# Expert results added to the residual rows in DRAM by accumulating scatters, in place of gathers in the final stage

## The chip, the cores and the metric

The kernel runs on one core of a Trainium2 chip. The metric is the device time of one execution in microseconds (us), the median over several executions. TensorE (PE in the profile), the vector engine (DVE), the scalar engine (ACT), GpSimd (POOL) and the sync engine (SP, here only a queue that issues DMAs) run side by side and are ordered by semaphores.

## What is computed

32 sequences of 64 tokens with 128 features each (2048 tokens) go through two transformer-like layers: an autocorrelation attention, a mixture of experts, a masked cross-attention, and a sum of adapters. The part that matters here is the mixture and what follows it:

```python
# x: residual after the first attention, xt: its layer norm, 2048 rows of 128
scores = softmax(xt @ wg)                      # 8 experts
gvals, gidx = top_k(scores, 2)                 # two experts for each token
gvals = gvals / clip(gvals.sum(-1), EPS)
cap = 512                                      # rows that an expert takes
...                                            # place of each pick in its expert, dropped from 512 on
h = gelu(disp @ w1 + b1)                       # 8 experts, 512 rows, 128 -> 512
y = h @ w2 + b2                                # 512 -> 128
x = x + sum over the two picks of gval * y[expert, place]
x = x + cross_attention(layernorm(x), ctx, ctx, mask, ...)   # with a layer norm inside
x = x + adapters(layernorm(x))
```

## The kernel before

**Layout.** A tile is 128 tokens (one for each partition) by 128 features; there are 16 tiles, worked on in 8 groups of two. `x1_all` holds the residual rows after the first attention, all 16 tiles, in SBUF. Loops are software pipelines: `step(j, k)` does stage 0 of group j, stage 1 of group j-1 and so on, and `on(k, lag)` says whether a stage takes part in step k.

**First stage (to about 82 us).** The attention. For each group the vector engine writes the normalised rows to `xh2_g`, and SP stores them to the DRAM tensor `expert_rows_in` (L446; row 0 of it is zeros).

**Routing (about 82 to 104 us).** The vector engine picks the two experts of each token (`hot`, one-hot), forms the gates (`gate`, L1244), the position of each pick in its expert (`pos`), and from it `place`, `chunk` and `from_slot` (the slot of a pick among 8 x 512). One-hot rows `hot_place` are built on the vector engine (L1282) and on GpSimd (L518), and TensorE turns them into `row_of`: for each of 32 chunks (4 for each expert) and each partition, the row of `expert_rows_in` that goes there. An unused place has row 0.

**Experts (about 104 to 177 us).** GpSimd issues 4 indirect gathers (128 rows of 512 bytes each) for each expert into `xr_g`, which has two halves, so that it runs at most two experts ahead (L530). TensorE transposes the rows (L932), multiplies by `w1` (L941), ACT applies gelu (L685), TensorE multiplies by `w2` into `bank[6]` (L951), and the vector engine adds `b2` into `y_g` (`expert_out`, L1328). SP stores `y_g` to the DRAM tensor `expert_rows_out` (L451). TensorE may write `bank[6]` for the next expert once `y_g` is written.

**Final stage (from about 177 us).** GpSimd waits until all 8 stores have landed and then gathers for each tile the two results of each token from `expert_rows_out` into `y_all` (L541, 32 indirect DMAs of 128 rows): 10 of them first, then 4 in each pipeline step, behind that step's power function `rstd3` (L556). The vector engine adds gate times result to `x1_all` (L1346 and L1358, 32 instructions). A step then runs: statistics of the three layer norms (L1386, L1389, L1395) and their sum `ve3` (L1404), the power on GpSimd (L556), `nmr3` (L1367), and in the next steps the normalised rows on ACT (L702), transpose, query (L1026), scores (L979), scaled scores `sc_g` (L1378), row maximum `nmax` (L1398), exponentials (L735), transpose (L988), product with the values (L1004), the offset matmuls (L1037), `x_all` (L1372), the adapter product (L1030), and the store of the output (L456). TensorE's order within a step is written out by hand: scores of one group, transpose of the exponentials of another, and so on. In the final stage each engine walks the same sequence of steps, and each waits for others inside a step.

```python
for t in range(PER * k + AHEAD, min(PER * k + AHEAD + PER, TILES)):
    gather(t)            # end of GpSimd's step k, AHEAD = 5; gather issues two indirect DMAs
```

## Time and profile before

| | us |
|---|---|
| median of 3 runs | 260.72 |
| lowest and highest | 259.1, 260.87 |
| span of the profiled execution | 256.1 |

| engine | busy us | share of the span |
|---|---|---|
| PE | 197.2 | 77% |
| DVE | 139.7 | 55% |
| ACT | 118.7 | 46% |
| POOL | 111.0 | 43% |

The span reaches from the first to the last instruction of one profiled execution; the timed runs hold some us around it. A share of busy time is an average over stages with different limits, so the stages are read one by one. L12 is line 12 of the kernel. "Landing" is the time from the start of a DMA's issue to its completion. PEclk is the clock granted to TensorE, as a share of 2.4 GHz.

### The profile page before, as it was taken

The numbers are of one execution on the slowest core, as the hardware profiler recorded it, in microseconds if no ns is written. First come the engines' busy times: TensorE is split into PE (matmuls) and PEld (weight loads), VectorE is DVE, ScalarE is ACT, GpSimd is POOL, SyncE is SP. The second block draws the span as 40 slices with busy tenths as digits, with TensorE's granted clock in tenths as the row PEclk, the third lists the DMA queues.
The fourth block names the chain that finished last, engine by engine and source line by source line (L and its number), as shares of the span: only waits on it lengthen the run. The fifth ranks groups of instructions, "written<-read, shape, count | busy, mean of one in ns | idle before, by whom it ended". The sixth has DMA issues, their size and how long they took to land.

```text
span 256.1 us, 4381 instructions
## 1 busy us (share of the span) xinstructions
PE 197.2 (77%) x1177; PEld 151.3 (59%) x1177; DVE 139.7 (55%) x602; ACT 118.7 (46%) x297; POOL 111.0 (43%) x129
## 2 busy tenths in 40 slices
PE   7668799999785983849999999995004585789873
PEld 2468699888564862734677776675002363566652
DVE  3687688887974788780111011111044578898760
ACT  2566787775312351334333455433002444688742
POOL 7168411011121029787655442000678788842320
PEclk9997999999996597576999999999655559999999
DMA  7869960000001000011312222111111111210011
GB/s 226 240 170 333 303 234 24 20 20 20 20 22 44 0 3 3 20 42 45 95 46 72 72 72 72 41 41 41 34 56 44 51 44 41 63 41 22 23 42 41
DMA packets 19547, 18.21 MB, mean 71 GB/s; under 512 B 2444, under 2 KB 15946, under 8 KB 19402
## 3 DMA queue, kind: packets, MB, share of 16 engines
q1 hardware_dynamic: 17080, 13.27, 17.2%
q0 software_dynamic: 2432, 4.73, 6.5%
q8 instruction: 7, 0.11, 0.2%
q14 instruction: 10, 0.08, 0.1%
q10 hardware_dynamic: 18, 0.00, 0.0%
HBM read 13.81 MB, written 4.19 MB: 70 GB/s over the span
## 4 chain that ended last, share of the span: by engine, by line
PE 35%; issue 23%; POOL 20%; DVE 7%; DMA 4%; SPq 4%; ACT 3%; DVEq 2%; POOLq 0%; ACTq 0%
PE bank L941 12%; PE bank L951 11%; POOL y_all L541 8%; POOL h_g L518 3%; POOL rstd L556 2%; PE bank L932 2%; POOL xr_g L530 2%; PE bank L1026 1%; DMA xr_g<-expert_rows_in,row_of 1%; PE bank L979 1%; SPq L422 1%; PE bank L996 1%; POOL rstd L499 1%; POOL a_rows L509 1%; ACT xh_g L702 1%
## 5 line engine op out<-in xcount | busy, mean ns | idle before, releaser
L541 POOL DMA_INDIRECT y_all<-expert_rows_out,from_slot x32 | 30.8, 963 | 33.2 <-DMA expert_rows_out<-y_g 24.5
L530 POOL DMA_INDIRECT xr_g<-expert_rows_in,row_of x32 | 33.4, 1045 | 19.3 <-PE bank L932 9.9
L685 ACT ACTIVATE h_g<-bank,cols 128x512 f32<-128x512 f32 x32 | 22.0, 688 | 33.6 <-PE bank L941 33.6
L941 PE MATMUL bank<-xrT_g,w_g 128*128 128x512 f32 x64 | 31.1, 632 | 0.9 <-ACT xrT_g L678 0.9
L951 PE MATMUL bank<-w_all,h_g 128*128 (+1 forms) x256 | 29.9, 275 | 0.0
L951 PEld LDWEIGHTS bank<-w_all,h_g 128*128 128x128 f32 x256 | 29.3, 192 | 0.5 <-issue 0.5
L499 POOL TENSOR_TENSOR rstd<-ve,cst 128x2 f32<-128x2 f32 x8 | 5.6, 699 | 42.2 <-DVE ve L1195 42.2
L1328 DVE TENSOR_TENSOR y_g<-bank,b_b 128x512 f32<-128x512 f32 x8 | 5.5, 692 | 31.7 <-PE bank L951 31.7
L702 ACT ACTIVATE xh_g<-x_all,nmr,rstd 128x128 f32<-128x128 f32 (+1 forms) x32 | 13.5, 482 | 19.4 <-DVE nmr L1367 19.4
L941 PEld LDWEIGHTS bank<-xrT_g,w_g 128*128 128x128 f32 x64 | 12.4, 205 | 14.1 <-issue 13.9
L556 POOL TENSOR_TENSOR rstd<-ve,cst 128x2 f32<-128x2 f32 (+2 forms) x12 | 12.4, 1034 | 17.4 <-DVE ve L1404 17.3
L1013 PE MATMUL bank<-cst,xh_g 128*128 128x128 f32 x16 | 3.9, 337 | 19.6 <-ACT xh_g L702 19.6
L1296 DVE COPY w_g<-w_all 128x512 f32 (+1 forms) x8 | 3.4, 426 | 21.8 <-PE bank L941 21.8
L518 POOL TENSOR_SCALAR h_g<-count,place 128x128 bf16<-128x128 bf16 x11 | 8.6, 799 | 15.1 <-DVE place L1267 15.1
L1346 DVE SCALAR_TENSOR_TENSOR x_all<-y_all,gate,x_all 128x128 f32<-128x128 f32 x16 | 5.6, 357 | 16.4 <-DMA y_all<-expert_rows_out,from_slot 16.3
L1013 PEld LDWEIGHTS bank<-cst,xh_g 128*128 128x128 f32 x16 | 2.2, 168 | 20.3 <-issue 18.3
L658 ACT ACTIVATE vw_all<-bank 128x256 f32<-128x256 f32 x8 | 3.1, 384 | 16.7 <-PE bank L897 16.7
L580 ACT ACTIVATE xh_g<-x_all,nmr,rstd 128x128 f32<-128x128 f32 (+1 forms) x16 | 6.9, 483 | 4.8 <-DVE nmr L1076 4.8
L895 PEld LDWEIGHTS bank<-wo,vT_g 128*128 128x128 f32 x32 | 6.7, 243 | 4.1 <-ACT vT_g L665 3.2
L895 PE MATMUL bank<-wo,vT_g 128*128 128x128 f32 x32 | 7.7, 355 | 1.8 <-ACT vT_g L665 1.8
L509 POOL DMA_INDIRECT a_rows<-in_L_ffn_W,a_idx x8 | 8.0, 1006 | 2.2 <-issue 2.2
L979 PE MATMUL bank<-kT_all,qT_g 128*128 128x128 f32 (+1 forms) x32 | 7.1, 355 | 2.5 <-ACT qT_g L742 2.4
(219 smaller groups left out, 527.9 us busy)
## 6 DMA issues: line engine op xcount, KB each, us to landing
w_all<-in_L_ffn_w SPq DMA_DIRECT2D x1, 2048.0 KB, 11.4
expert_rows_out<-y_g SPq DMA_DIRECT2D x8, 256.0 KB, 2.6
mask_i<-in_mask_Bx1xS_ik SPq DMA_DIRECT2D x1, 1024.0 KB, 7.9
expert_rows_in<-xh_g SPq DMA_DIRECT2D x8, 128.0 KB, 1.8
out<-fin_g SPq DMA_DIRECT2D x8, 128.0 KB, 1.8
ctx_all<-in_ctx SPq DMA_DIRECT2D x1, 768.0 KB, 7.4
cst<-in_constants SPq DMA_DIRECT2D x1, 576.0 KB, 4.2
x_all<-in_x SPq DMA_DIRECT2D x2, 256.0 KB, 3.5
```

The source lines that it names most:

```text
L499: pool.tensor_tensor(rstd2[:], ve2[:], neghalf[:, 0:PER], ALU.pow).then_inc(s_rstd2_ok, 1)
L509: pool.indirect_dma_start(out=a_rows[:, i, :], out_offset=None, in_=WA.rearrange("a o d -> (a o) d"), in_offset=bass.IndirectOffsetOnAxis( ...
L518: last = pool.tensor_scalar(hot_place[:, i, :], count16[:], place[:, i // TILES, i % TILES:i % TILES + 1], None, ALU.is_equal)
L530: pool.indirect_dma_start(out=xr_g[:, e % 2, c, :], out_offset=None, in_=xbuf, in_offset=bass.IndirectOffsetOnAxis(ap=row_of[:, e * SC + c ...
L541: pool.indirect_dma_start(out=y_all[:, t, k, :], out_offset=None, in_=ybuf, in_offset=bass.IndirectOffsetOnAxis(ap=from_slot[:, k, t:t + 1 ...
L556: pool.tensor_tensor(rstd3[:].rearrange("p n t -> p (n t)")[:, cols], ve3[:, cols], neghalf[:, cols], ALU.pow).then_inc(s_rstd3_ok, 1)
L685: act.activation(h_g[:, c, :], bank[1 + c][:, :], ACT.Gelu, bias=cols35[:, bass.ds(HC * e + c, 1)]).then_inc(s_gelu, 1)
L702: last = act.activation(dst[:, t, :], src[:, bass.ds(PER * g + t, 1), :].rearrange("p a d -> p (a d)"), ACT.Identity, bias=nmr3[:, n, t:t ...
L895: pe.matmul(o, vT_g[:, j % 2, t * P:(t + 1) * P], wo1[:], start=True, stop=False)
L941: pe.matmul(bank[1 + c][:, :], w1_g[:, c * P:(c + 1) * P], xrT_g[:], start=True, stop=True).then_inc(s_f1, 1)
L951: last = pe.matmul(bank[6][:, s * D:(s + 1) * D], h_g[:, c, s * P:(s + 1) * P], w2_all[:, bass.ds(e, 1), c, :].rearrange("p a d -> p (a d) ...
L979: last = pe.matmul(bank[7][:, t * P:(t + 1) * P], qT_g[:, t * P:(t + 1) * P], kT_all[:, bass.ds(PER * (j - 2) + t, 1), :].rearrange("p a d ...
```

## The change

Gates travel with the rows, and the residual rows travel to DRAM. Rows of `expert_rows_in` become 136 wide: 128 features and the gates of the token's 8 experts (`dense`, zero for experts that it did not pick). GpSimd builds `dense` after the gates, with two multiplications and an addition, and SP stores it in one DMA of 2048 pieces of 32 bytes. SP also stores the residual rows of each group to a new DRAM tensor `token_rows` (`x1buf`), behind the store of the normalised rows.

GpSimd gathers the rows of 6 experts at once (`xr_own` and the space of `ctx_all` hold all 8), then for each expert issues `combine(e)`: 4 indirect scatters that add the gated results to the rows of `token_rows` (`dest_of` is the row; unused places go to spare rows). `combine(e)` waits for the expert's results and until every scatter of the expert before has landed, since two experts may name the same token. The gathers of experts 6 and 7 stand behind `combine(0)` and `combine(1)`.

`expert_out` on the vector engine gets a second instruction (times the gate that came with the row) and writes into the space of `y_all`. In the final stage SP waits for the last scatter and loads `x1_all` back, group by group; the 32 gathers and the 32 additions are gone. The store of the results (L451), `keep`, `tmp2` and `from_slot` are gone, four small instructions that form `dest_of` are new, and the loops over experts are written out. Declarations of semaphores and small tiles are left out below.

```diff
-AHEAD = 5
+AHEAD = 6
+WIDE = P + 8
+OWN = 5
...
-xbuf = nc.dram_tensor("expert_rows_in", [1 + TOKENS, D], F32, kind="Internal").ap()
-ybuf = nc.dram_tensor("expert_rows_out", [SLOTS, D], F32, kind="Internal").ap()
+xbuf = nc.dram_tensor("expert_rows_in", [1 + TOKENS, WIDE], F32, kind="Internal").ap()
+x1buf = nc.dram_tensor("token_rows", [TOKENS + CAP, D], F32, kind="Internal").ap()
...
-live = y_all[:, :, 0, :]
+y_of = y_all[:].rearrange("p t k d -> p (t k) d").rearrange("p (e c) d -> p e c d", c=SC)
...
+xr_own = sb("xr_own", [P, OWN, SC, WIDE])
+spare = ctx_all[:].rearrange("p t d -> p (t d)")[:, 0:(EXPERTS - OWN) * SC * WIDE]
+xr_spare = spare.rearrange("p (e c w) -> p e c w", c=SC, w=WIDE)
...
+def xr_of(e):
+    return xr_own[:, e] if e < OWN else xr_spare[:, e - OWN]
...
+live = mask_i[:].bitcast(F32).rearrange("p (t k) -> p t k", k=P)
...
-s_xr_in = [sem(f"s_xr_in{i}") for i in range(2)]
-g_in = [sem(f"s_gather{i}") for i in range(AHEAD + 1)]
+s_xr_in = [sem(f"s_xr_in{i}") for i in range(EXPERTS)]
+s_x2_in = [sem(f"s_x2_in{i}") for i in range(GROUPS)]
...
+    x1_rows = x1buf[0:TOKENS, :].rearrange("(t p) d -> p t d", p=P)
...
-        sp.dma_start(tiles(rows, j), xh2_g[:]).then_inc(s_xh2_out, 16)
...
-    with sp.Fori(0, EXPERTS) as e:
-        sp.wait_ge(s_y, e + 1)
-        sp.dma_start(ybuf[bass.ds(e * CAP, CAP), :].rearrange("(c p) d -> p c d", c=SC), y_g[:]
-                     ).then_inc(s_y_out, 16)
+        sp.dma_start(tiles(rows, j)[:, :, 0:D], xh2_g[:]).then_inc(s_xh2_out, 16)
+        sp.dma_start(tiles(x1_rows, j), tiles(x1_all, j)).then_inc(s_x1_out, 16)
+    sp.wait_ge(s_dense, 1)
+    sp.dma_start(rows[:, :, D:WIDE], dense[:]).then_inc(s_dense_out, 16)
...
+    sp.wait_ge(s_combined, 16 * CHUNKS)
+    for g in range(GROUPS):
+        sp.dma_start(tiles(x1_all, g), tiles(x1_rows, g)).then_inc(s_x2_in[g], 16)
...
-    sp.wait_ge(s_y_out, 16 * EXPERTS)
+    sp.wait_ge(s_x1_out, 16 * GROUPS)
+    sp.wait_ge(s_dense_out, 16)
+    sp.wait_ge(s_combined, 16 * CHUNKS)
...
+    pool.wait_ge(s_gated, 1)
+    for k in range(2):
+        pool.tensor_tensor(part[:, k], hot[:, :, k, :].rearrange("p e t -> p t e"),
+                           gate[:, k, :].unsqueeze(2).to_broadcast([P, TILES, EXPERTS]), ALU.mult)
+    pool.drain()
+    pool.tensor_tensor(dense[:], part[:, 0], part[:, 1], ALU.add).then_inc(s_dense, 1)
...
-    for e in range(EXPERTS):
-        if e > 1:
-            pool.wait_ge(s_xrT, e - 1)
+    pool.wait_ge(s_dense_out, 16)
...
+    def gather(e):
...
-            pool.indirect_dma_start(out=xr_g[:, e % 2, c, :], out_offset=None, in_=xbuf,
+            pool.indirect_dma_start(out=xr_of(e)[:, c, :], out_offset=None, in_=xbuf,
...
-                                    ).then_inc(s_xr_in[e % 2], 16)
...
-    pool.wait_ge(s_vec_in, 16)
-    pool.wait_ge(s_y_out, 16 * EXPERTS)
...
-    def gather(t):
-        for k in range(2):
-            pool.indirect_dma_start(out=y_all[:, t, k, :], out_offset=None, in_=ybuf,
-                                    in_offset=bass.IndirectOffsetOnAxis(
-                                        ap=from_slot[:, k, t:t + 1], axis=0)
-                                    ).then_inc(g_in[t % len(g_in)], 16)
+                                    ).then_inc(s_xr_in[e], 16)
...
+    def combine(e):
+        pool.wait_ge(s_y, e + 1)
+        pool.wait_ge(s_x1_out, 16 * GROUPS)
+        if e == 0:
+            pool.wait_ge(s_dest, 1)
+        else:
+            pool.wait_ge(s_combined, 16 * SC * e)
+        for c in range(SC):
+            pool.indirect_dma_start(out=x1buf, out_offset=bass.IndirectOffsetOnAxis(
+                                        ap=dest_of[:, e * SC + c:e * SC + c + 1], axis=0),
+                                    in_=y_of[:, e, c, :], in_offset=None, compute_op=ALU.add
+                                    ).then_inc(s_combined, 16)
...
+    for e in range(AHEAD):
+        gather(e)
+    for e in range(EXPERTS):
+        combine(e)
+        if e + AHEAD < EXPERTS:
+            gather(e + AHEAD)
...
-        for t in range(PER * k + AHEAD, min(PER * k + AHEAD + PER, TILES)):
-            gather(t)
...
-    for t in range(AHEAD):
-        gather(t)
...
-    def turn_rows(e, half, nth, first=False):
-        pe.wait_ge(s_xr_in[half], 16 * SC * nth)
-        if not first:
+    def turn_rows(e):
+        pe.wait_ge(s_xr_in[e], 16 * SC)
+        if e > 0:
...
-            last = pe.transpose(bank[5][:, c * P:(c + 1) * P], xr_g[:, half, c, :], ident)
+            last = pe.transpose(bank[5][:, c * P:(c + 1) * P], xr_of(e)[:, c, 0:D], ident)
...
-    def expert(e, next_half=None, nth=None, first=False):
+    def expert(e):
+        first = e == 0
...
-        if nth is not None:
-            turn_rows(e + 1, next_half, nth)
+        if e + 1 < EXPERTS:
+            turn_rows(e + 1)
...
-    turn_rows(0, 0, 1, first=True)
+    turn_rows(0)
...
-    expert(0, 1, 1, first=True)
-    with pe.Fori(0, EXPERTS // 2 - 1) as i:
-        expert(2 * i + 1, 0, i + 2)
-        expert(2 * i + 2, 1, i + 2)
-    expert(EXPERTS - 1)
+    for e in range(EXPERTS):
+        expert(e)
...
-    v.tensor_tensor(gate[:], col[:, 3:5, :], col[:, 7:8, :].to_broadcast([P, 2, TILES]), ALU.mult)
+    v.tensor_tensor(gate[:], col[:, 3:5, :], col[:, 7:8, :].to_broadcast([P, 2, TILES]), ALU.mult
+                    ).then_inc(s_gated, 1)
...
-    v.tensor_scalar(keep[:], pos[:], float(CAP), None, ALU.is_lt)
...
-    v.tensor_tensor(gate[:], gate[:], keep[:], ALU.mult)
-    v.tensor_tensor(tmp2[:], pos[:], keep[:], ALU.mult)
-    v.drain()
-    v.tensor_tensor(from_slot[:], tmp2[:], base[:], ALU.add)
+    v.drain()
...
+    v.tensor_scalar(spill[:], tile_no[:, 0:SC], float(P), lane1, ALU.mult, ALU.add)
+    v.drain()
+    v.tensor_scalar(spill[:], spill[:], float(TOKENS), None, ALU.add)
+    v.drain()
+    v.scalar_tensor_tensor(out=unused[:], in0=row_of[:].rearrange("p (e c) -> p e c", c=SC), scalar=0.0,
+                           in1=spill[:].unsqueeze(1).to_broadcast([P, EXPERTS, SC]),
+                           op0=ALU.is_equal, op1=ALU.mult)
+    v.drain()
+    v.scalar_tensor_tensor(out=dest_of[:], in0=row_of[:], scalar=-1.0,
+                           in1=unused[:].rearrange("p e c -> p (e c)"),
+                           op0=ALU.add, op1=ALU.add).then_inc(s_dest, 1)
...
-    def expert_out(e, first=False):
+    def expert_out(e):
...
-        if not first:
-            v.wait_ge(s_y_out, 16 * e)
-        v.tensor_tensor(y_g[:], bank[6][:, :].rearrange("p (s d) -> p s d", s=SC),
-                        b2_b[:, bass.ds(e, 1), :].to_broadcast([P, SC, D]), ALU.add).then_inc(s_y, 1)
...
-    first_layer(1)
-    expert_out(0, first=True)
-    with v.Fori(1, EXPERTS - 1) as e:
-        first_layer(e + 1)
+        v.tensor_tensor(y_of[:, e], bank[6][:, :].rearrange("p (s d) -> p s d", s=SC),
+                        b2_b[:, e:e + 1, :].to_broadcast([P, SC, D]), ALU.add)
+        v.drain()
+        v.tensor_tensor(y_of[:, e], y_of[:, e],
+                        xr_of(e)[:, :, D + e:D + e + 1].to_broadcast([P, SC, D]), ALU.mult).then_inc(s_y, 1)
...
+    for e in range(EXPERTS):
+        if e + 1 < EXPERTS:
+            first_layer(e + 1)
...
-    expert_out(EXPERTS - 1)
...
-        if on(k, 0):
-            for t in range(PER):
-                i = PER * j + t
-                v.wait_ge(g_in[i % len(g_in)], 32 * (i // len(g_in) + 1))
-                v.scalar_tensor_tensor(out=x1_all[:, PER * j + t, :], in0=y_all[:, PER * j + t, 0, :],
-                                       scalar=gate[:, 0, PER * j + t:PER * j + t + 1],
-                                       in1=x1_all[:, PER * j + t, :], op0=ALU.mult, op1=ALU.add)
...
-        if on(k, 0):
-            for t in range(PER):
-                last = v.scalar_tensor_tensor(out=x1_all[:, PER * j + t, :], in0=y_all[:, PER * j + t, 1, :],
-                                              scalar=gate[:, 1, PER * j + t:PER * j + t + 1],
-                                              in1=x1_all[:, PER * j + t, :], op0=ALU.mult, op1=ALU.add)
...
+                v.wait_ge(s_x2_in[j], 16)
```

## Rows read from the trace of the kernel before

**Rows 1.** Chain that ended last, end of the experts (start us, us, what).

```profile
176.36 0.70 DVE y_g L1328
177.22 2.29 DMA expert_rows_out<-y_g
...
180.27 0.95 POOL y_all L541
```

**Rows 2.** Stretches: length, busy PE PEld DVE ACT POOL, PEclk, DMA share, GB/s.

```profile
127.00:177.00 50.00, 49.43 (x300) 36.88 (x298) 7.36 (x13) 21.50 (x35) 15.29 (x17) 1.00 0.20 59
...
192.50:211.00 18.50, 11.88 (x35) 7.62 (x35) 9.95 (x47) 7.15 (x22) 14.94 (x17) 0.50 0.17 47
211.00:234.00 23.00, 17.25 (x98) 12.89 (x98) 19.39 (x100) 15.40 (x48) 15.07 (x14) 0.99 0.13 40
```

**Rows 3.** Vector engine in time (start, us, line, operation, count [idle before]), routing.

```profile
90.44 0.19 DVE L1244 TENSOR_TENSOR gate<-col 128x32 f32<-128x32 f32 x1
...
94.16 0.18 DVE L1267 SCALAR_TENSOR_TENSOR place<-chunk,pos 128x32 f32<-128x32 f32 x1
```

**Rows 4.** GpSimd, the same view: the one-hot rows, the first gather and the sixteenth.

```profile
94.45 8.61 POOL L518 TENSOR_SCALAR h_g<-count,place 128x128 bf16<-128x128 bf16 x11 [15.10 <-DVE place L1267]
104.28 1.09 POOL L530 DMA_INDIRECT xr_g<-expert_rows_in,row_of  x1 [1.23 <-DVE row_of L1289]
...
126.21 0.95 POOL L530 DMA_INDIRECT xr_g<-expert_rows_in,row_of  x1 [0.30 <-issue]
```

**Rows 5.** The tile of gathered expert rows, its DMAs.

```profile
DMA to landing us min/median/max: 2.4/2.5/3.8
```

**Rows 6.** DMA queues and issues (part 3 and part 6 of the page).

```profile
q1 hardware_dynamic: 17080, 13.27, 17.2%
q0 software_dynamic: 2432, 4.73, 6.5%
...
expert_rows_in<-xh_g SPq DMA_DIRECT2D x8, 128.0 KB, 1.8
...
x_all<-in_x SPq DMA_DIRECT2D x2, 256.0 KB, 3.5
```

**Rows 7.** The final stage's scaled means, vector engine: one in each pipeline step.

```profile
193.28 0.17 DVE L1367 SCALAR_TENSOR_TENSOR nmr<-mv,rstd 128x6 f32<-128x6 f32 x1 [0.73 <-POOL rstd L556]
...
210.78 0.17 DVE L1367 SCALAR_TENSOR_TENSOR nmr<-mv,rstd 128x6 f32<-128x6 f32 x1 [0.37 <-POOL rstd L556]
...
228.97 0.16 DVE L1367 SCALAR_TENSOR_TENSOR nmr<-mv,rstd 128x6 f32<-128x6 f32 x1
...
234.00 0.17 DVE L1367 SCALAR_TENSOR_TENSOR nmr<-mv,rstd 128x6 f32<-128x6 f32 x1 [0.66 <-POOL rstd L556]
```

**Rows 8.** All engines, two early steps of the final stage.

```profile
197.42 1.22 PE L979 MATMUL bank<-kT_all,qT_g 128*128 128x128 f32 x4 [0.56 <-ACT qT_g L742]
...
199.09 0.42 DVE L1378 SCALAR_TENSOR_TENSOR sc_g<-bank,penalty 128x256 f32<-128x256 f32 x1
...
200.48 0.19 DVE L1398 TENSOR_SCALAR nmax<-nmax 128x2 f32<-128x2 f32 x1
...
200.90 0.17 DVE L1404 TENSOR_TENSOR ve<-mv,eps 128x6 f32<-128x6 f32 x1
...
201.15 0.39 ACT L735 ACTIVATE p_g<-sc_g,nmax 128x128 f32<-128x128 f32 x1
...
202.56 0.47 ACT L742 ACTIVATE qT_g<-bank,cols 128x256 f32<-128x256 f32 x1 [0.55 <-PE bank L1026]
...
205.21 1.22 PE L1004 MATMUL bank<-vw_all,pT_g 128*128 128x128 f32 x4 [0.47 <-ACT pT_g L711]
...
206.47 0.50 DVE L1395 BATCH_NORM_STATS2 st<-bank 128x6 f32<-128x128 f32 x2 [0.32 <-PE bank L1004]
...
207.57 0.17 DVE L1404 TENSOR_TENSOR ve<-mv,eps 128x6 f32<-128x6 f32 x1
```

**Rows 9.** Groups of GpSimd by shape.

```profile
L556 POOL TENSOR_TENSOR rstd<-ve,cst 128x4 f32<-128x4 f32 x4 | 4.1, 1020 | 10.0 <-DVE ve L1404 10.0
```

More of the change, by code:

```diff
@@ L189, in build @@
         base = sb("base", [P, 2, TILES])
-        keep = sb("keep", [P, 2, TILES])
-        tmp2 = sb("tmp2", [P, 2, TILES])
-        from_slot = sb("from_slot", [P, 2, TILES], I32)
         gate = sb("gate", [P, 2, TILES])
+        part = sb("part", [P, 2, TILES, EXPERTS])
+        dense = sb("dense", [P, TILES, EXPERTS])
         chunk = sb("chunk", [P, 2, TILES])
@@ L202, in build @@
         row_of = sb("row_of", [P, CHUNKS], I32)
-        zeros = sb("zeros", [1, D])
+        spill = sb("spill", [P, SC])
+        unused = sb("unused", [P, EXPERTS, SC])
+        dest_of = sb("dest_of", [P, CHUNKS], I32)
+        zeros = sb("zeros", [1, WIDE])
         w1_all = sb("w1_all", [P, EXPERTS, HID])
@@ L211, in build @@
         w1_g = sb("w1_g", [P, HID])
-        xr_g = sb("xr_g", [P, 2, SC, D])
+        xr_own = sb("xr_own", [P, OWN, SC, WIDE])
[3 more added lines that the diff above has]
+            return xr_own[:, e] if e < OWN else xr_spare[:, e - OWN]
         xrT_g = sb("xrT_g", [P, CAP])
@@ L216, in build @@
         hot_place = h_g[:].rearrange("p c s -> p (c s)").bitcast(BF16).rearrange("p (i q) -> p i q", q=P)
-        y_g = sb("y_g", [P, SC, D])
         wq1 = sb("wq1", [P, D])
@@ L353, in build @@
         s_y = sem("s_y")
-        s_y_out = sem("s_y_out")
+        s_combined = sem("s_combined")
+        s_dest = sem("s_dest")
+        s_gated = sem("s_gated")
+        s_dense = sem("s_dense")
+        s_dense_out = sem("s_dense_out")
+        s_x1_out = sem("s_x1_out")
         s_var3 = sem("s_var3")
```

## The prediction, made before the changed kernel was run

> **What bounds the kernel now.** I read the page first (busy time, the 40 slices), then the stretches, then the chain that ended last, then each engine in time. The experts are TensorE's: from 127 to 177 us it is busy 49.43 of 50 us at the full clock [rows 2] (a stretch's line gives its length, then each engine's busy time). Nothing that is hidden beside them costs time, and nothing makes them shorter. At 176.36 the last result is formed, its store lands 2.3 us later, and GpSimd starts the first of 32 gathers at 180.27 [rows 1]. Ten stand in front of the first power of the final stage, four in each of the next steps. From 192.5 to 211 GpSimd is busy 14.94 of 18.5 us, more than any other engine, and with the 0.3 us between two indirect DMAs it is nearly full; TensorE has half its clock (0.50, that is 1.2 GHz) after it stood idle from 176 to about 194 [rows 2]. So the final stage starts at GpSimd's pace. The first scaled mean is at 193.28, the fourth at 210.78, the seventh at 228.97 and the eighth at 234.00 [rows 7]; the first three steps took 5.8 us each, and the step with no gather in it, the last, 5.03. From 234.00 to the end are 22.1 us, without a gather.
>
> What decides is therefore two numbers: T, when the last scatter has landed, and F, from there to the end. Before, both are hard to part; after, the loads stand between them.
>
> **F, the final stage without gathers.** SP issues a load of 128 KB at once after T. No load of that size is in the trace: stores of 128 KB land in 1.8 us, loads of 256 KB at the start in 3.5 us [rows 6]. I take 2.2 (1.8 to 3.5). The other seven loads follow at SP's pace and are not waited for. Statistics of a pair up to `ve3` take 1.27 us, from 206.47 to the end at 207.74 [rows 8], of which the wait-free part without other pieces is about 1.1; the power of one pair is about 0.8. With 0.1 us for the wake-up, the first scaled mean is at T + 4.2.
>
> From there, with t = 0 at the first scaled mean:
> - Before, the scores of the first group end at 197.42 + 1.22 = 198.64, 5.36 after 193.28 [rows 7, 8], at half clock. That chain (normalise, transpose, query, scores) has no gather in it and stays. So `sc_g` starts at 5.4 at the earliest. From `sc_g` to the end of `ve3` were 1.98 us (199.09 to 201.07) [rows 8], the power 0.8: third scaled mean at 8.3 (11.5 before).
> - In the third step the row maximum is ready 1.58 us after `sc_g` (199.09 to 200.67), at 7.0. From the first exponential to the query's eviction 1.41 us (201.15 to 202.56, with a matmul in it that is done earlier here, so 1.0), from that to the end of the product with the values 3.87 (202.56 to 206.43), then 1.27 to `ve3` [rows 8] and 1.02 for the power of four columns [rows 9]: 7.0 + 1.0 + 3.9 + 1.3 + 1.0 and 0.2 of wake-ups = 14.4 for the fourth mean, where it was 17.5.
> - Before, the clock came back at 211 [rows 2], 17.7 us after the first mean. TensorE's work starts just as thinly here, so I take the same, and the step from the fourth to the fifth lies mostly at half clock: 7.1 us, the 6.1 of the step before it (8.3 to 14.4) and about 1.0 for the offset matmuls and a power of six columns that now lie in it.
> - Three more full steps at the full clock, by the 5.03 us from 228.97 to 234.00, where vector engine and GpSimd alone set the pace [rows 7]: 15.1.
> Sum to the eighth mean 36.6 (before 40.7), then the unchanged 22.1. So F = 4.2 + 36.6 + 22.1 = 62.9 us. Bounds: 58.5 if TensorE had its full clock at once (each of the first steps about 5 instead of 6 to 7), 66 if the loads take 3.5 and the clock comes back a step later.
>
> The vector engine's 32 additions of about 0.35 us lay beside GpSimd's gathers; their 11 us are in the paces above and come off no further.
>
> **T, the last scatter.** All indirect DMAs are GpSimd's, one after the other. The first gather is at 104.28, the sixteenth ends at 127.16, at a pitch of 1.25 us apart from three that are stretched [rows 4]. The change lets it go on to 24: 127.16 + 8 x 1.25 = 137.2. `combine(0)`, four scatters, I cost like gathers for the issue: 5.0 us, though the results of expert 0 are there since about 126. Gathers for expert 6: 5.0. `combine(1)`: 5.0. Gathers for expert 7: 5.0. With 0.3 us for a start, `combine(2)` starts at 157.5, when TensorE is past the fourth expert. From here on each combine must also wait until the one before has landed: three pitches of 1.25, the landing L of the fourth scatter, and 0.3 us for the restart, 4.05 + L. The last lands at T = 157.5 + 6 x 3.75 + 5 x 0.3 + 6 L = 181.5 + 6 L. For each 0.1 us in L the kernel pays 0.6.
>
> L is not in the trace. A gather lands in 2.4 to 3.8 us from the start of its issue, median 2.5 [rows 5]: that is the lower end. The scatter has to read the DRAM row, add and write it back; the write alone, as a plain store of 128 KB, takes 1.8 us from issue [rows 6]. One after the other: 2.5 + 1.8 = 4.3, the upper end. I take the middle, 3.4, since part of the store's 1.8 is its issue. T = 201.9 (196.5 to 207.3). The last expert's result, ready at 176.36 + 0.7 + 0.8 for the second instruction = 177.9, is far ahead of `combine(7)` (about 194.7): the experts no longer set the end, GpSimd's queue does. What was idle on GpSimd from about 156 to 180 is now full, and it overflows by more than the final stage gives back.
>
> The Trainium skill, "DMA: Bandwidth & Descriptors", section "Anatomy of one DMA — SWDGE (gpsimd) path", gives a DMA from GpSimd about 2.0 us plus its bytes over 436 GB/s, 2.15 us for 64 KB, most of it the confirmation of the write; the gathers' 2.5 us agree roughly. With 2.15 for L the sum would be T = 194.4, about 7.5 us less than mine. The same page, section "Rules for kernel authors", says that an accumulating DMA must wait for any other on the same bytes: so this fixed time is paid once for each expert instead of being hidden.
>
> **The small parts.**
> - `dense`: gates are ready at 90.63 [rows 3]. Three GpSimd instructions of about 0.8 us (as L518: 8.61 us for 11) [rows 4] end at 93.1, before `place` at about 94 [rows 3]; GpSimd was idle there, so nothing moves. The store: 2048 pieces. By the mean over the plain queue, 0.172 x 16 x 256.1 us / 17080 = 41 ns each [rows 6], on 16 engines 5.3 us and 1.8 us of latency; landed at about 100.7, 3.5 us ahead of the first gather. By the mean over GpSimd's queue, 0.065 x 16 x 256.1 / 2432 = 110 ns, it would be 109.6: 5.3 us late, all of it on T.
> - `keep`, the gate's product, `tmp2` and `from_slot` stand between 93.69 and 94.16 before `place` [rows 3]: 0.4 us less for GpSimd's one-hot rows and all behind them. Gain 0.4.
> - `dest_of`, four vector instructions and drains, about 1.0 us behind `row_of`: the experts' first matmuls start some 10 us later, after the first rows; nothing.
> - Second instruction in `expert_out`: TensorE writes `bank[6]` again after 3.4 us of first-layer work, and the vector engine is busy 7.36 of 50 us [rows 2]; nothing.
> - Stores of the residual rows: SP's queue and the DMA engines are nearly idle in the first stage; each stands behind the store that it could delay; nothing. Loops written out: nothing, TensorE's 49.43 of 50 us stay.
>
> **Sum.** 201.9 - 0.4 + 62.9 = 264.4 us of span, against 256.1: 8.3 us more. The median of the runs shown is 260.72, 4.6 above the span; I keep the 4.6: 269.0 us.
>
> **Rivals.**
> - *Quick landing.* The accumulate is hidden in the landing as a gather's is: L = 2.4, the shortest gather [rows 5]. T = 195.5, span 258.4, time 263.0, about no change. For it: DMA engines are used to only 0.20 [rows 2]. Against: a read and a write of DRAM follow each other. The Trainium skill's fixed cost above would make it 261.5.
> - *Cheap scatters* (the other side). The issue of a scatter takes GpSimd less than a gather. With a pitch s and L = s + 1.25, T is 148.6 + 26 s + 6 L. At s = 0.9: T = 184.9, span 247.8, time 252.4. It decides from s below about 1.07 (T below 190.6). Against: the gathers, of rows in and of results, take 0.95 and 0.3 of gap alike [rows 1, 4]; nothing says that the other direction is shorter.
> - *Dear scatters.* More for GpSimd to write (a row to read and one to write): pitch 1.6 adds 26 x 0.35 = 9.1: time 278.
> - *Late gates.* The small pieces delay all gathers by 5.3: time 274.3.
>
> **How the numbers follow.** Forecast 0.55, quick landing 0.18, cheap scatters 0.07, dear scatters 0.10, late gates 0.10. About 1% is what a measurement of this kernel can tell from no change: 258.1 to 263.3 is no change. Faster: the cheap scatters, 0.07, and 0.01 of the quick landing with a short F. No change: most of the quick landing, 0.13. Slower: the rest, 0.79. The range: 261 is L near 2.1 with this F, or 2.5 with the shorter F; 279 is the upper L (T + 5.4, 274.4) with a later clock, or the dear scatters.
>
> **What would show it.** After: 24 gathers without a break up to about 137; from then to about 200 GpSimd full or waiting for its own scatters, the longest waits of its queue being on DMA into `token_rows` (about 2.5 us, six times); the last result of the experts at about 178 as now; TensorE idle from 177 to about 208; from the first scaled mean to the end about 59 us instead of 62.8. Wrong would be: a landing outside 2.4 to 4.3, a pitch other than 1.25, the first gather after 105, or a final stage whose first steps are as long as before although no gather is in them.

## The result, and the profile after

The changed kernel takes 284.5 us (median of 4 runs, 282.86 to 285.85) where the kernel before takes 259.91 (258.32 to 260.87): a ratio of 1.0949, 95% interval 1.0876 to 1.1022. That is slower by 24.6 us, where 8.3 were forecast, and above the range (261 to 279). The profiled execution has a span of 283.7 us. Of the two executions of one experiment below (half of the scatters) the one that took 1.6% longer, at a lower granted clock, is not compared.

First the stretches (length, then busy time of PE, PEld, DVE, ACT and POOL, the granted clock, the DMA share, GB/s), cut where the stages end. They answer to [rows 2].

```profile
127.00:177.00 50.00, 48.97 (x294) 36.18 (x294) 11.17 (x18) 21.30 (x33) 38.36 (x32) 1.00 0.31 43
177.00:222.30 45.30, 0.89 (x9) 0.65 (x7) 1.38 (x2) 1.76 (x3) 29.04 (x19) 0.54 0.33 29
222.30:244.00 21.70, 12.51 (x41) 8.29 (x41) 9.83 (x48) 8.18 (x25) 3.13 (x4) 0.55 0.17 48
244.00:261.50 17.50, 15.99 (x88) 11.51 (x89) 13.68 (x78) 13.56 (x45) 5.24 (x4) 1.00 0.06 16
261.50:283.70 22.20, 15.60 (x89) 11.64 (x88) 11.85 (x59) 11.76 (x35) 3.79 (x5) 0.98 0.13 36
```

TensorE is nearly as busy from 127 to 177 us as before (48.97 us for 49.43), and then does next to nothing for 45 us. In these 45 us hardly anything but GpSimd works, 29.04 us busy in 19 instructions, all of them scatters. This gap is where the time went. TensorE's first matmul of the final stage shows its length (in brackets), first in the kernel before, then in the changed one:

```profile
194.50 0.66 PE L1013 MATMUL bank<-cst,xh_g 128*128 128x128 f32 x2 [18.07 <-ACT xh_g L702]
227.60 0.66 PE L1041 MATMUL bank<-cst,xh_g 128*128 128x128 f32 x2 [49.71 <-ACT xh_g L732]
```

GpSimd of the changed kernel in order of time (start, duration, line, operation; in brackets the idle time before it and what ended it), answering to [rows 4]:

```profile
106.70 1.10 POOL L557 DMA_INDIRECT xr_own<-expert_rows_in,row_of  x1 [1.23 <-DVE row_of L1314]
...
137.94 0.95 POOL L557 DMA_INDIRECT ctx_all<-expert_rows_in,row_of  x1 [0.30 <-issue]
139.19 1.66 POOL L570 DMA_INDIRECT token_rows<-y_all,dest_of  x1 [0.30 <-issue]
...
146.77 1.02 POOL L557 DMA_INDIRECT ctx_all<-expert_rows_in,row_of  x1 [0.30 <-issue]
...
164.94 1.62 POOL L570 DMA_INDIRECT token_rows<-y_all,dest_of  x1 [0.30 <-issue]
...
170.62 1.55 POOL L570 DMA_INDIRECT token_rows<-y_all,dest_of  x1 [0.30 <-issue]
174.66 1.55 POOL L570 DMA_INDIRECT token_rows<-y_all,dest_of  x1 [2.49 <-DMA token_rows<-y_all,dest_of]
176.52 1.55 POOL L570 DMA_INDIRECT token_rows<-y_all,dest_of  x1 [0.30 <-issue]
...
213.44 1.55 POOL L570 DMA_INDIRECT token_rows<-y_all,dest_of  x1 [2.59 <-DMA token_rows<-y_all,dest_of]
...
219.02 1.55 POOL L570 DMA_INDIRECT token_rows<-y_all,dest_of  x1 [0.30 <-issue]
```

The gathers run without a break to 138.9 and the combines alternate with the last gathers, as the diff says. But a scatter holds GpSimd for 1.55 us where a gather holds it for 0.95. From the fourth combine on (174.66) each waits some 2.5 us for the landing of the one before; combines start 9.7 us apart (164.94, 174.66, and the last at 213.44), while the results of the experts come every 7.45 us up to the sixth (at 124.89, 132.33 and so on to 162.12).

The vector engine in time shows when the last result was there (answering to [rows 1]):

```profile
177.82 0.69 DVE L1362 TENSOR_TENSOR y_all<-bank,b_b 128x512 f32<-128x512 f32 x1 [5.55 <-PE bank L982]
178.59 0.69 DVE L1365 TENSOR_TENSOR y_all<-y_all,ctx_all 128x512 f32<-128x512 f32 x1
```

The view of the tile `token_rows` (count, duration in ns min/median/max, first and last start) shows how long a scatter takes from issue to landing, answering to [rows 5]:

```profile
L570 POOL DMA_INDIRECT token_rows<-y_all,dest_of x32: 1552/1554/1662, 139.2 to 219.0; - x32
...
DMA to landing us min/median/max: 1.8/3.3/3.4
```

The experts are done at 179.3 and the last scatter is issued at 219.02. The landing is 3.3 us (the line covers the plain stores of the rows, 1.8, and the loads back, 2.4, too; the six scatters on the chain that ended last took 3.22 to 3.36). The chain that ended last, of the changed kernel, joins the two ends:

```profile
209.30 3.36 DMA token_rows<-y_all,dest_of
...
212.73 0.71 issue
213.44 1.55 POOL token_rows L570
...
219.02 3.22 DMA token_rows<-y_all,dest_of
222.25 2.21 DMA x_all<-token_rows
225.62 0.73 POOL rstd L592
```

And the scaled means of the final stage, one in each step, answering to [rows 7]:

```profile
226.38 0.17 DVE L1390 SCALAR_TENSOR_TENSOR nmr<-mv,rstd 128x6 f32<-128x6 f32 x1 [0.84 <-POOL rstd L592]
...
240.43 0.17 DVE L1390 SCALAR_TENSOR_TENSOR nmr<-mv,rstd 128x6 f32<-128x6 f32 x1 [0.34 <-POOL rstd L592]
...
246.49 0.17 DVE L1390 SCALAR_TENSOR_TENSOR nmr<-mv,rstd 128x6 f32<-128x6 f32 x1 [0.66 <-POOL rstd L592]
...
256.55 0.17 DVE L1390 SCALAR_TENSOR_TENSOR nmr<-mv,rstd 128x6 f32<-128x6 f32 x1 [0.66 <-POOL rstd L592]
...
261.59 0.17 DVE L1390 SCALAR_TENSOR_TENSOR nmr<-mv,rstd 128x6 f32<-128x6 f32 x1 [0.57 <-POOL rstd L592]
```

The fourth mean is 14.05 us after the first (17.5 before), the eighth 35.2 us after it (40.7 before), and from there to the end are 22.1 us, to the tenth of a us the same as before.

### The profile page after: what moved, and what is told of

Its sections match the earlier page's. It is cut to its first block, busy times and chain, and to the rows that moved or that the text cites. A ratio compares the mean times of both kernels' runs of the same rounds, so it can differ in the third digit from the quotient of the medians.

```text
span 283.7 us, 4253 instructions
## 1 busy us (share of the span) xinstructions
PE 194.2 (68%) x1177; PEld 149.0 (53%) x1177; DVE 136.9 (48%) x578; ACT 117.6 (41%) x297; POOL 131.8 (46%) x132
## 4 chain that ended last, share of the span: by engine, by line
POOL 33%; issue 27%; PE 14%; DMA 9%; DVE 7%; ACT 5%; SPq 3%; DVEq 1%; POOLq 0%; ACTq 0%
POOL token_rows L570 14%; POOL xr_own L557 8%; DMA token_rows<-y_all,dest_of 7%; POOL ctx_all L557 4%; POOL h_g L545 3%; ACT xh_g L732 2%; PE bank L1007 2%; PE bank L1054 2%; PE bank L1058 1%; DMA w_c<-in_L_ffn_weights 1%; SPq L437 1%; POOL a_rows L529 1%; POOL rstd L592 1%; PE bank L1065 1%; PE bank L1024 1%
## 5 line engine op out<-in xcount | busy, mean ns | idle before, releaser
L570 POOL DMA_INDIRECT token_rows<-y_all,dest_of x32 | 50.0, 1564 | 21.0 <-DMA token_rows<-y_all,dest_of 12.8
L592 POOL TENSOR_TENSOR rstd<-ve,cst 128x2 f32<-128x2 f32 (+2 forms) x12 | 12.2, 1013 | 44.9 <-DVE ve L1428 44.9
L982 PE MATMUL bank<-w_all,h_g 128*128 128x128 f32 x256 | 29.9, 275 | 0.0
L1410 DVE BATCH_NORM_STATS2 st<-x_all 128x6 f32<-128x128 f32 x16 | 3.9, 285 | 45.8 <-DMA x_all<-token_rows 45.2
L557 POOL DMA_INDIRECT xr_own<-expert_rows_in,row_of x20 | 21.4, 1069 | 7.0 <-issue 5.8
L1362 DVE TENSOR_TENSOR y_all<-bank,b_b 128x512 f32<-128x512 f32 x8 | 5.5, 692 | 31.3 <-PE bank L982 31.3
L972 PEld LDWEIGHTS bank<-xrT_g,w_g 128*128 128x128 f32 x64 | 12.1, 200 | 13.8 <-issue 13.5
L557 POOL DMA_INDIRECT ctx_all<-expert_rows_in,row_of x12 | 12.0, 1000 | 3.7 <-issue 3.7
L1332 DVE COPY w_g<-w_all 128x512 f32<-128x512 f32 x8 | 3.9, 491 | 14.8 <-PE bank L972 14.8
L925 PE MATMUL bank<-wo,vT_g 128*128 128x128 f32 x32 | 6.8, 324 | 2.8 <-ACT vT_g L695 2.8
L642 ACT ACTIVATE exp_g<-diff_g 128x272 f32<-128x272 f32 x8 | 3.4, 430 | 12.2 <-DVE diff_g L1168 12.2
```

Of the source, the lines that this page charges most:

```text
L557: pool.indirect_dma_start(out=xr_of(e)[:, c, :], out_offset=None, in_=xbuf, in_offset=bass.IndirectOffsetOnAxis(ap=row_of[:, e * SC + c:e ...
L570: pool.indirect_dma_start(out=x1buf, out_offset=bass.IndirectOffsetOnAxis(ap=dest_of[:, e * SC + c:e * SC + c + 1], axis=0), in_=y_of[:, e ...
L592: pool.tensor_tensor(rstd3[:].rearrange("p n t -> p (n t)")[:, cols], ve3[:, cols], neghalf[:, cols], ALU.pow).then_inc(s_rstd3_ok, 1)
L925: pe.matmul(o, vT_g[:, j % 2, t * P:(t + 1) * P], wo1[:], start=True, stop=False)
L972: pe.matmul(bank[1 + c][:, :], w1_g[:, c * P:(c + 1) * P], xrT_g[:], start=True, stop=True).then_inc(s_f1, 1)
L982: last = pe.matmul(bank[6][:, s * D:(s + 1) * D], h_g[:, c, s * P:(s + 1) * P], w2_all[:, bass.ds(e, 1), c, :].rearrange("p a d -> p (a d) ...
```

## The experiments

Two theories stood against each other. **The queue**: T, when the last scatter has landed, is the sum of what GpSimd issues and waits for, and the long issue of a scatter is the cost that had been missed. **The ordering**: the wait of each combine for the landing of the one before is what costs, either by itself or because the DMA engines can't do more. A third question was why a scatter is dear: the addition, the direction, or its rows. The changed kernel was not run again beside the experiments. The kernel before was: 258.48 us beside the first four, 258.72 beside the others, where it took 259.91 in the result. So a difference from 284.5 us can be off by some 1.4 us, and the stretch from the first gather to the first scaled mean, read within each profile, is the surer number; it is 119.7 us in the changed kernel (106.70 to 226.38).

**A plain scatter.**

```diff
-  in_=y_of[:, e, c, :], in_offset=None, compute_op=ALU.add
+  in_=y_of[:, e, c, :], in_offset=None
```

> The changed kernel with scatters that write instead of add (so the output lacks the residual rows and one of each token's two results). In the changed kernel a scatter holds GpSimd for 1.55 us, a gather for 0.95. If the addition makes the issue long: 0.95 us for a plain scatter, 32 x 0.6 = 19 us less on GpSimd's queue, and a landing nearer the gather's 2.5 than 3.3, some 3 us more over the waits: 261 to 263 us instead of 284.5. If the direction (list of rows on the DRAM side that is written) makes it long: 1.55 us stays and the time is 280 to 284.

Measured: 264.08 us, ratio to the kernel before 1.020 (1.006 to 1.034), a little above the 261 to 263 expected. The groups of GpSimd (count, then busy us and mean ns, then idle before and its releasers):

```profile
L570 POOL DMA_INDIRECT token_rows<-y_all,dest_of x32 | 31.7, 990 | 20.1 <-DMA token_rows<-y_all,dest_of 11.9 <-issue 8.2
L557 POOL DMA_INDIRECT xr_own<-expert_rows_in,row_of x20 | 21.4, 1071 | 7.0 <-issue 5.8 <-DVE row_of L1314 1.2
```

The same kernel, view of the tile:

```profile
L570 POOL DMA_INDIRECT token_rows<-y_all,dest_of x32: 963/969/1505, 137.8 to 198.5; - x32
...
DMA to landing us min/median/max: 1.8/2.2/3.9
```

The issue falls from 1.55 to 0.97 us, the gather's length, with the same list of rows, the same direction and the same waits. So it is the addition that makes the issue long. The landing falls too, from 3.3 to 2.2. From the first gather to the first scaled mean are 99.5 us (105.29 to 204.78), 20.2 less than in the changed kernel; 14.9 of them are in the 26 scatter pitches (a pitch is the issue and the gap behind it) that are on the path. By the medians the single edit takes 20.4 us off. What in an addition takes GpSimd longer, no run shows.

**Two targets, so that neighbours need not wait.**

```diff
...
+  x1odd = nc.dram_tensor("token_rows_odd", [TOKENS + CAP, D], F32, kind="Internal").ap()
-  pool.wait_ge(s_combined, 16 * SC * e)
+  pool.wait_ge(s_combined[e % 2], 16 * SC * (e // 2))       # from e = 2 on
...
-  pool.indirect_dma_start(out=x1buf, ...
+  pool.indirect_dma_start(out=(x1buf, x1odd)[e % 2], ...
```

> Results of even experts are added into one DRAM tensor, those of odd experts into a second one, so that a combine waits for the one two experts before, which has long landed; the final stage loads the first tensor only (the odd experts' results are left out). If the ordering wait is pure loss on GpSimd's queue: the five waits of 2.55 us go, net of the 0.3 us gap that stays, 11.3 us: 273 us. If the waits only cover a limit of the DMA engines (scatters back to back land ever later): under 4 us less.

Measured: 272.31 us, ratio 1.052 (1.037 to 1.066), 12.2 us below the changed kernel and near the expected 273. In its profile 108.3 us lie between the first gather and the first scaled mean (104.44 to 212.70), 11.4 less than in the changed kernel. The groups of GpSimd show that the waits are gone, that nothing comes in their place, and that the issue is as long as ever:

```profile
L573 POOL DMA_INDIRECT token_rows<-y_all,dest_of x16 | 25.1, 1569 | 4.9 <-issue 4.9
L573 POOL DMA_INDIRECT token_rows_odd<-y_all,dest_of x16 | 24.9, 1558 | 4.9 <-issue 4.3 <-DMA token_rows<-y_all,dest_of 0.3 <-DVE y_all L1368 0.3
```

So the ordering costs some 11 us, and the DMA engines have room: back to back, scatters land in about 3.3 us (3.2 to 3.4 for those into the second tensor), as they did with the waits. This is part of the sum and not a rival to it.

**Half of the scatters.**

```diff
-  for c in range(SC):              # in combine(e)
+  for c in range(SC // 2):
...
```

The counts that the semaphores wait for are halved too.

> Only the first two of the four scatters of each expert are issued (half of the results are left out). If the last landing is the sum of GpSimd's queue, 16 x 1.86 = 29.8 us go and all five waits stay: 254.7 us. If the landing waits were the greater part and shrink with the bytes, more than 32 us. If the experts or the DMA engines set the end, less than 20.

Measured: 252.4 us in the one execution that is compared, 2.3 below the expected 254.7 and 32.1 below the changed kernel; by itself this number does not part the first theory (29.8 less) from the second (over 32). The profile does. It is that of the other execution, of 256.37 us, which is no hindrance for the part that GpSimd paces. Its waits, from the view of who waited for whom (us in total, times, longest):

```profile
POOL token_rows L570 <- DMA token_rows<-y_all,dest_of: 14.5, 5, 4.4
```

Five waits as in the changed kernel, but 14.5 us in place of 12.8, one of them 4.4 long. From the first gather to the first scaled mean its profile has 91.9 us (105.57 to 197.43), 27.8 less than the changed kernel's; with the 1.7 of the longer waits 29.5, against the 29.8 of 16 pitches. So the waits did not shrink with the bytes, and the issue time of each scatter left out came off the time in full.

**Half of the rows in each scatter.**

```diff
-  ap=dest_of[:, ...], in_=y_of[:, e, c, :]
+  ap=dest_of[0:P // 2, ...], in_=y_of[0:P // 2, e, c, :]
```

> The changed kernel with every scatter on 64 of the 128 partitions (half of the results are left out, the number of scatters stays 32). If the 1.55 us of an accumulating scatter are spent for each row, it takes some 0.8 us, 32 x 0.75 = 24 us less: 260.5 us. If they are spent for each DMA: 1.55 us and 284 us. The landing (3.3 us) falls by the same 0.75 in the first case, which adds some 4 us over the waits and is counted in neither.

Measured: 275.99 us, between the two expectations, and nearer to "for each DMA". The view of the tile:

```profile
L570 POOL DMA_INDIRECT token_rows<-y_all,dest_of x32: 1406/1412/1636, 136.3 to 210.3; - x32
...
DMA to landing us min/median/max: 1.8/2.9/3.1
```

64 rows less save 0.14 us of 1.55. A line through both points gives 1.27 us for the DMA and 2.2 ns for a row; fewer rows in a scatter help little, fewer scatters help, as the experiment before showed. From the first gather to the first scaled mean it takes 113.4 us (103.87 to 217.29), 6.3 less than the changed kernel: the 26 pitches are 3.7 shorter in all, the five waits and the last landing 1.9. The other 2 us of the median are not the edit's: the first gather is 2.8 us earlier, after code that is the same in both.

**Fewer gathers ahead.**

```diff
-AHEAD = 6
+AHEAD = 4
```

> The changed kernel with the gathers of 4 experts ahead instead of 6: the same 64 indirect DMAs, but the gathers for experts 4 to 7 stand between the combines and cover two more landing waits. If the end is the sum of GpSimd's queue, two waits of 2.55 us net of the 0.3 us gap go: 4.5 us less, 280.0 us, though TensorE now waits for rows of experts 5 to 7 and its last result is some 10 us later. If the experts' end decides: slower, by up to 10 us, 294.

Measured: 280.04 us, ratio 1.080 (1.073 to 1.088), as expected (280.0). The gathers now stand between more of the combines, three landing waits are left, and TensorE is late. Its line in the view of who waited for whom:

```profile
DVE y_all L1362 <- PE bank L982: 51.0, 8, 10.4
```

The vector engine waits for TensorE 51.0 us in these 8 waits (31.3 in the changed kernel), TensorE being late with its rows. Its last result is there 15.8 us later, at 195.1 instead of 179.3, and still ahead of the last combine, which starts at 207.31:

```profile
194.37 0.69 DVE L1365 TENSOR_TENSOR y_all<-y_all,ctx_all 128x512 f32<-128x512 f32 x1
```

The kernel is faster all the same, by 4.5 us in the medians and by 3.8 from the first gather to the first scaled mean (115.9, 104.43 to 220.28). The experts don't set the end; GpSimd's queue does.

**No handing over at all.** The kernel before, without its 32 final gathers and 32 additions:

```diff
-  pool.wait_ge(s_y_out, 16 * EXPERTS)
...
-  for t in range(PER * k + AHEAD, min(PER * k + AHEAD + PER, TILES)):
-      gather(t)
-  for t in range(AHEAD):
-      gather(t)
...
```

> The kernel before with its 32 final gathers and the 32 additions left out (the experts' results don't reach the output), so that the final stage starts when the last expert is done. It shows the floor under any way of handing over. In the changed kernel 57.3 us lie between the first scaled mean and the end; started at 177.1 + 1.1 + 0.9 = 179.1 this gives 236.4 us of span, 241 us of time, if the stage without gathers is as long here. If the gathers cost nothing there, the stage is as long as before (62.8): 246.5 us.

Measured: 241.10 us, ratio 0.931 (0.918 to 0.944). The first scaled mean is at 182.47 in a span of 239.7: 57.2 us to the end, as in the changed kernel (57.3).

The vector engine of this kernel in time, its first scaled mean:

```profile
182.47 0.17 DVE L1348 SCALAR_TENSOR_TENSOR nmr<-mv,rstd 128x6 f32<-128x6 f32 x1 [0.91 <-POOL rstd L555]
```

It starts 3.4 us later than expected, 3 of them since this execution was later at the first gather already (107.42 against 104.28). So handing over costs the kernel before 17.4 us (258.48 to 241.10), or 19.5 if both profiles are counted from the first gather (151.8 against 132.3), and with the rest as it is another way of doing it can't win more than that. Of this, 5.6 us are the pace of the final stage (57.2 in place of 62.8 from the first mean on); the rest is the delay before its first step.

**A version without the addition.** The experiments say: keep the plain length of a scatter and drop the wait. Then each pick needs a row of its own.

```diff
+  ybuf = nc.dram_tensor("picked_rows", [2 * TOKENS + SLOTS, D], F32, kind="Internal").ap()
+  v.tensor_scalar(tile_k[:, 1, :], tile_no, float(TILES), None, ALU.add)   # second picks: tile number + 16
...
+  def scatter(e):                       # no gates, no wait for the expert before
       pool.wait_ge(s_y, e + 1)
...
+      for c in range(SC):
+          pool.indirect_dma_start(out=ybuf, out_offset=bass.IndirectOffsetOnAxis(
+              ap=dest_of[:, e * SC + c:e * SC + c + 1], axis=0),
+              in_=y_of[:, e, c, :], in_offset=None).then_inc(s_combined, 16)
...
   sp.wait_ge(s_combined, 16 * CHUNKS)   # then both rows of every token by plain loads
+  for g in range(GROUPS):
+      for k in range(2):
+          sp.dma_start(y_all[:, PER * g:PER * g + PER, k, :], tiles(y_rows[k], g)).then_inc(s_y_in[g], 16)
```

The residual rows and the gates stay in SBUF, and the additions of the kernel before (L1346, L1358) come back. All rows for picks are filled with zeros during the attention, so that a dropped pick adds nothing.

> A new version with the same output as the reference: each pick has a DRAM row of its own (first pick of a token in the first 2048 rows, second pick in the next), so the scatters are plain, need no gates, no residual rows in DRAM and no wait for each other; the final stage loads both rows and adds gate times row from SBUF as the kernel before does. GpSimd: 64 indirect DMAs at a pitch of 1.26 us from 104.5 and about 3.4 of stretched ones, last issue at 187.3, landed at 189.5; loads 2.8, additions and statistics 3.5: first scaled mean at about 196 (193.3 before), then 57.3 as in the changed kernel and about 2 for the additions: span 255, time 259.5, the same as before within 1%. If plain scatters are as dear as accumulating ones when they leave SBUF beside the experts: 279. If the additions cost nothing in the final stage: 257.

Measured in 10 runs: 257.93 us, against 258.72 for the kernel before in 13: ratio 0.9942 (0.9903 to 0.9980). It is 27 us faster than the changed kernel and about as fast as the kernel before: the ratio's interval leaves out 1, but the gain of 0.6% is small, and the same time within 1% (259.5) was what was expected. GpSimd's queue is full from the first gather to the last scatter; the group of the scatters has no idle time but the gap between two DMAs:

```profile
L557 POOL DMA_INDIRECT picked_rows<-y_all,dest_of x32 | 31.3, 979 | 9.8 <-issue 9.8
```

GpSimd of this version in time, its last scatter and its first power:

```profile
190.57 0.97 POOL L557 DMA_INDIRECT picked_rows<-y_all,dest_of  x1 [0.30 <-issue]
198.08 0.76 POOL L578 TENSOR_TENSOR rstd<-ve,cst 128x2 f32<-128x2 f32 x1 [6.53 <-DVE ve L1427]
```

And its vector engine, the last result, the first addition and the first scaled mean:

```profile
177.97 0.69 DVE L1354 TENSOR_TENSOR y_all<-bank,b_b 128x512 f32<-128x512 f32 x1 [6.32 <-PE bank L968]
195.57 0.61 DVE L1369 SCALAR_TENSOR_TENSOR x_all<-y_all,gate,x_all 128x128 f32<-128x128 f32 x2 [16.90 <-DMA y_all<-picked_rows]
...
199.12 0.16 DVE L1390 SCALAR_TENSOR_TENSOR nmr<-mv,rstd 128x6 f32<-128x6 f32 x1
```

The experts end at 178.7, the last scatter is issued 12 us later, and the first scaled mean is at 199.12, with 58.7 us to the end. 64 indirect DMAs at 1.25 to 1.27 us, some 81 us, don't fit beside experts that last 72 (104.28 to 176.36 in the kernel before). The profiled execution was the slowest of the ten (259.81 us); its first gather was at 107.57, as late as in the kernel with no handing over, and its first scaled mean 3 us later than expected for that reason.

## Why the prediction was wrong

The direction and the path held: GpSimd's queue sets the end, and it overflows by more than the final stage gives back. The price of one term in it did not. The span was forecast as 264.4 us and is 283.7. By its own terms:

| term | forecast, us | measured, us | difference |
|---|---|---|---|
| first gather issued | 103.9 (0.4 less) | 106.70 | +2.8 |
| 24 gathers, to the first scatter | 33.2 | 32.5 | -0.7 |
| 8 later gathers | 10.0 | 10.7 | +0.7 |
| 26 pitches of a scatter | 32.5 | 48.7 | +16.2 |
| 5 landings with the restart behind them | 3.7 each | 4.10 each | +2.0 |
| last landing | 3.4 | 3.2 | -0.2 |
| F, last landing to the end | 62.9 | 61.4 | -1.5 |
| span | 264.4 | 283.7 | +19.3 |

**The step that failed** is "`combine(0)`, four scatters, I cost like gathers for the issue": 1.25 us with the gap. An accumulating scatter takes 1.86 with the gap, and 26 of them on the path make 16.2 of the 19.3 us. The plain scatter settles the cause: without the addition the same DMA takes 0.97. The rival "dear scatters" had this longer issue, at a pitch of 1.6 and a chance of 0.10; its price by the same formula at 1.86 is 26 x 0.61 = 15.9. The forecast itself bounded the landing from both sides, but took the issue of an operation that no row showed from the nearest row, with no upper end; only a rival had one, and that was too low. The prediction let the addition lengthen the landing and not the issue, without a reason for the difference.

**The landing**, the unknown that got all the care, came out near: 3.4 forecast, 3.3 measured. That is in part luck, since 3.4 was the middle between 2.5 and 4.3 and the reason given for the middle was thin. The restart behind it was mis-sized: from the issue of a combine's last scatter to the next combine are 4.10 us, of which nearly 0.8 are the restart (212.66 to 213.44) that I had put at 0.3; this makes the 2.0 us in the table. The Trainium skill, "DMA: Bandwidth & Descriptors", section "Anatomy of one DMA — SWDGE (gpsimd) path", gives about 2.0 us plus bytes over 436 GB/s, from which 2.15 for 64 KB is an estimate: the plain scatter's 2.2 agrees with it, the accumulating one's 3.3 does not, and there the measurement decides. The Trainium skill's rule that an accumulating DMA must wait for an earlier one on the same bytes ("Rules for kernel authors", same page) was kept in every kernel here that adds, and no run shows what comes of breaking it; keeping it costs what the two targets gave back, some 11 us.

**F** was right to 1.5 us: first mean at T + 4.1 (4.2 forecast), fourth mean 14.05 after it (14.4), eighth 35.2 (36.6), then 22.1. Most of the difference is the step from the fourth to the fifth (7.1 forecast, 6.06 measured). The clock, forecast to come back 17.7 us after the first mean, was at 0.50 of its full speed from 240 to 241 us and at 1.00 from 242 to 243, so it came back some 15 us after it; that this shortened the step is likely, but no run shows it. That the gathers paced this stage before is shown by leaving them out: 57.2 us from the first mean in place of 62.8.

**The start** at 106.70 is not the change's doing: two kernels with the same code up to that point have their first gather at 103.87 and 104.43 (half rows, fewer gathers ahead). Executions differ here by up to 3 us. A first gather after 105 was named as a sign of being wrong, but "late gates" did not happen: the store of the gates was issued at 95.5 and landed 3.5 us later, well ahead, and the first gather waited for `row_of`, as GpSimd of the changed kernel in time shows, and below it the view of the tile `dense`:

```profile
95.05 0.46 POOL L541 TENSOR_TENSOR dense<-part 128x128 f32<-128x128 f32 x1 [1.15 <-issue]
...
106.70 1.10 POOL L557 DMA_INDIRECT xr_own<-expert_rows_in,row_of  x1 [1.23 <-DVE row_of L1314]
...
L465 SPq DMA_DIRECT2D expert_rows_in<-dense x1: 388/388/388, 95.5 to 95.5; - x1
...
DMA to landing us min/median/max: 3.5/3.5/3.5
```

**The 4.6 us** between span and median were no constant. An execution of the changed kernel that took 285.47 us had a span of 283.7, 1.8 less; the 256.1 of the kernel before and 1.8 are 257.9, so its profiled execution was quicker than its timed ones. Here the median is 0.8 above the span, which takes 3.8 us off: 269.0 + 19.3 - 3.8 = 284.5.

"Quick landing" and "cheap scatters" are out by the landing of 3.3 and the issue of 1.55. The small parts costed at nothing (the second instruction of `expert_out`, `dest_of`, the stores of the residual rows, the written-out loops) cost nothing that the profile shows: from the first gather to the experts' last result are 72.6 us (106.70 to 179.28), 72.8 before (104.28 to 177.05).

## What to carry to other kernels

An operation that takes work off a stage puts it on the queue that issues it: count issue time times instructions on that one queue before anything else, here 32 x 1.86 + 32 x 1.25 = 99.5 us beside experts that last 72. Where the trace does not show an instruction of the new kind, its issue needs an upper bound of its own, since a queue multiplies it by its count. And an in-place sum forces an order: giving each addend its own row costs a second load for each group and additions on an engine with time to spare, and saves both the dear issue and the wait (257.93 us in place of 284.5).

## What the runs showed of the hardware

- An indirect DMA of 128 rows of 512 bytes holds GpSimd for 0.95 us as a gather, 0.97 as a plain scatter and 1.55 as a scatter that adds; with 64 rows the last takes 1.41, so nearly all of it is a price of the DMA and not of its rows. I had expected the three alike.
- From issue to landing a plain scatter takes 2.2 us, less than a gather (median 2.5 to 2.7), and one that adds 3.3. Single ones take longer: one plain scatter of the kernel with plain scatters took 3.9, one that adds 5.2 with half of the scatters.
- When GpSimd has waited for a DMA to land, its next indirect DMA starts nearly 0.8 us after the landing (212.66 to 213.44 in the changed kernel, 0.71 of it "issue"), against 0.3 between two DMAs.
- After 50 us of idleness as after 18 TensorE began the final stage at half its clock: the stretch after the loads has 0.55 and the next 1.00, before they were 0.50 and 0.99 [rows 2]. The longer gap cost no more than its own length. Nor does a short gap spare the stage the low clock: without any handing over TensorE was idle for 3.94 us and found its full clock, which fell to half in the first steps, where it was busy for 0.31 and then about 3 of every 4 us; the fourth scaled mean came 13.8 us after the first (14.05 in the changed kernel). The stretches of that kernel, with the granted clock third from the end:

```profile
180.00:184.00 4.00, 0.31 (x2) 0.20 (x2) 2.33 (x12) 2.42 (x5) 0.87 (x2) 1.00 0.21 66
184.00:188.00 4.00, 2.96 (x9) 1.75 (x8) 0.55 (x2) 1.62 (x4) 0.55 (x1) 0.55 0.00 0
188.00:192.00 4.00, 2.71 (x9) 1.75 (x8) 1.89 (x11) 1.62 (x6) 0.69 (x1) 0.50 0.00 0
```
